# Order of TensorE's products in the z stage of an adapter + FFN kernel: products of 512 columns apart from products of 392

**Trace summary.** How to read it: one execution, slowest core, us unless ns; L and a number is a source line. 1 busy time by engine, 2 the same in 40 slices (tenths; PEclk the granted TensorE clock), 3 DMA queues, 4 the chain that set the end, 5 groups by cost and what they waited for, 6 DMA issues and landing times.

```text
span 74.0 us, 1112 instructions
## 1 busy us (share of the span) xinstructions
PE 68.9 (93%) x381; PEld 60.7 (82%) x381; DVE 46.0 (62%) x126; ACT 39.3 (53%) x88; POOL 9.3 (13%) x12
## 2 busy tenths in 40 slices
PE   5999999999999999999999999999999999999600
PEld 2389999999999999988888888888888888899500
DVE  0075609996499959899866373318195670818870
ACT  6365239975699534308328069571914619079500
POOL 1000000000000000000000089100603315060000
PEclk9999999999999999999999999999999999999999
DMA  0989999999995000003332500000306003030434
GB/s 8 297 251 312 340 397 326 414 416 403 385 387 194 3 0 0 4 9 142 85 112 87 127 15 0 0 0 0 146 6 260 18 31 120 0 142 0 154 129 142
DMA packets 5957, 10.85 MB, mean 147 GB/s; under 512 B 576, under 2 KB 2368, under 8 KB 5952
## 3 DMA queue, kind: packets, MB, share of 16 engines
q1 hardware_dynamic: 5952, 10.78, 41.3%
HBM read 8.16 MB, written 2.62 MB: 146 GB/s over the span
## 4 chain that ended last, share of the span: by engine, by line
PE 93%; DVE 2%; ACT 1%; DVEq 1%; issue 0%
PE ps L670 31%; PE ps L608 14%; PE ps L616 11%; PE ps L706 9%; PE ps L733 7%; PE ps L659 5%; PE ps L661 5%; PE ps L738 5%; PE ps L699 5%; DVE x_out L536 1%; ACT x_f L341 1%; DVE x_out L522 1%; DVEq L84 1%; DVE gamma L532 0%; DVEq L520 0%
## 5 line engine op out<-in xcount | busy, mean ns | idle before, releaser
L670 PE MATMUL ps<-MR,x 128*128 128x512 f32 (+1 forms) x84 | 18.8, 376 | 0.0
L670 PEld LDWEIGHTS ps<-MR,x 128*128 128x128 f32 x84 | 15.5, 188 | 2.6
L273 POOL TENSOR_TENSOR x_out<-x_out,z_b 128x512 f32<-128x512 f32 x7 | 9.0, 1294 | 56.5 <-DVE z_b L514 56.5
L425 DVE TENSOR_TENSOR fold<-fold_f,fold 128x384 fp32r<-128x384 f32 (+1 forms) x12 | 6.8, 601 | 7.6 <-ACT fold L279 7.4
L608 PE MATMUL ps<-fold 128*128 128x384 f32 x60 | 10.9, 334 | 0.0
L348 ACT ACTIVATE x_f<-z_b 128x512 f32<-128x512 f32 x7 | 4.4, 631 | 11.2 <-DVE z_b L514 11.1
L608 PEld LDWEIGHTS ps<-fold 128*128 128x128 f32 x60 | 10.3, 188 | 0.0
L616 PE MATMUL ps<-fold 128*128 128x256 f32 x60 | 9.2, 311 | 0.0
L616 PEld LDWEIGHTS ps<-fold 128*128 128x128 f32 x60 | 8.7, 214 | 0.5 <-ACT fold L279 0.3
L279 ACT ACTIVATE fold<-fold_f 128x384 fp32r<-128x384 f32 (+1 forms) x12 | 6.2, 553 | 5.4 <-DMA fold_f<-w_fold 5.4
L659 PE MATMUL ps<-MR,x 128*128 128x272 f32 x32 | 7.9, 288 | 0.0
(11 more groups left out here) (65 smaller groups left out, 81.2 us busy)
## 6 DMA issues: line engine op xcount, KB each, us to landing
x_f<-x SPq DMA_DIRECT2D x4, 512.0 KB, 9.5
x_out<-x_tok SPq DMA_DIRECT2D x2, 1024.0 KB, 13.4
out<-x_out SPq DMA_DIRECT2D x7, 256.0 KB, 2.0
fold_f<-w_fold SPq DMA_DIRECT2D x2, 640.0 KB, 7.5
fold_f<-w_fold SPq DMA_DIRECT2D x4, 192.0 KB, 3.4
fold_f<-w_fold SPq DMA_DIRECT2D x2, 256.0 KB, 3.5
blocks_dram<-blocks SPq DMA_DIRECT2D x2, 256.0 KB, 2.1
gt_f<-blocks_dram SPq DMA_DIRECT2D x8, 64.0 KB, 2.1
```

The lines of the kernel that those rows point to most:

```text
L273: pool.tensor_tensor(x_out[:, t, :], x_out[:, t, :], z_b[:, t % 3, :], ALU.add).then_inc(xz_done, 1)
L425: dve.tensor_tensor(lo, raw, hi.bitcast(F32), ALU.subtract).then_inc(lo_done, 1)
L670: return pe.matmul(ps[:, Z_BANKS[t % 3], cols], lhs, M_part(k, j, cols), start=(k == 0 and (i, j) == PRODUCTS[0]), stop=(k == KC and (i, j ...
```

**Old kernel.**

| | before |
|---|---|
| time, median of 3 runs | 75.01 us (74.95 to 75.95) |
| profiled execution, its own time / its span | 75.82 us / 74.0 us |
| PE busy, share of span | 68.9 us, 93% |
| VectorE (DVE) / ScalarE (ACT) / GpSimd (POOL) busy | 46.0 / 39.3 / 9.3 us |
| granted TensorE clock | full in all 40 slices |
| chain that ended last: PE / DVE / ACT | 93% / 2% / 1% of the span |
| z matmuls of x (L670), 84 | 18.8 us busy, mean 376 ns |
| z matmuls of gt (L670), 21 | 5.7 us busy, mean 395 ns |

**Reference program.**

```python
base = einsum('btd,od->bto', x, W)
gates = softmax(top2(x @ Wr.T + 5 * onehot(language)))         # 8 experts, 2 chosen
y = base + 2 * einsum('bter,bte,eor->bto', einsum('btd,erd->bter', x, A), gates, B)
z = y @ V.T + b                                                # the second layer
u = einsum('bsd,edr->ebsr', y, C)
m = einsum('ebsr,ero,e->bso', u, G, p)
gamma = minimum(0.5 * norm(z) / (norm(m) + 1e-6), 1.0)         # norms over the 512 outputs
out = x + z + gamma * m
```

**Modification.** TensorE's instruction order alone changes; the matmuls, their operands, their number and the other engines' programs stay the same. In each tile of z the 8 matmuls of 512 columns (`z_of_x_high`) stand in one run and the 4 of 392 (`z_of_x_low`) in another, and two tiles' runs of 392 stand side by side: tiles 0 and 1, 3 and 4, 5 and 6 (tile 2's low run stands behind tile 1's). To that end `m_tile(0)` stands between tile 3's high and low run, tile 4's low run stands ahead of `z_of_gated(3)`, and tile 6's low run ahead of `z_of_gated(5)`.

```diff
@@ -663,23 +663,40 @@
                                        start=False, stop=(k == KC - 1), skip_group_check=True)
                 mm.then_inc(hl_done, 1)
 
-            def z_product(t, k, i, j):
+            def z_product(t, k, i, j, first=False):
                 half = t // HT
                 lhs = x_part(half, i, k, tile_cols(t)) if k < KC else gt[:, half, i, tile_cols(t)]
                 cols = slice(RIDE, O) if k < KC and (i, j) == (LO, HI) else slice(0, O)
                 return pe.matmul(ps[:, Z_BANKS[t % 3], cols], lhs, M_part(k, j, cols),
-                                 start=(k == 0 and (i, j) == PRODUCTS[0]), stop=(k == KC and (i, j) == PRODUCTS[-1]),
-                                 skip_group_check=True)
-
-            def z_of_x(t):
+                                 start=first, stop=(k == KC and (i, j) == PRODUCTS[-1]), skip_group_check=True)
+
+            def z_begins(t):
                 if t >= 3:
                     pe.wait_ge(zb_done, t - 2)
                 if t == 0:
                     pe.wait_ge(M_lo_done, FOLD_BANKS)
                     pe.wait_ge(z_ride_done, 1)
+
+
+
+            def z_of_x_high(t, first):
                 for k in range(KC):
-                    for i, j in PRODUCTS:
-                        z_product(t, k, i, j)
+                    z_product(t, k, HI, HI, first=first and k == 0)
+                    z_product(t, k, HI, LO)
+
+            def z_of_x_low(t, first):
+                for k in range(KC):
+                    z_product(t, k, LO, HI, first=first and k == 0)
+
+            def z_high_low(t):
+                z_begins(t)
+                z_of_x_high(t, True)
+                z_of_x_low(t, False)
+
+            def z_low_high(t):
+                z_begins(t)
+                z_of_x_low(t, True)
+                z_of_x_high(t, False)
 
             def z_of_gated(t):
                 pe.wait_ge(gt_lo_done, t // HT + 1)
@@ -742,28 +759,34 @@
                 fold_chunk(k)
             h_and_logits(0)
             h_and_logits(1)
-            z_of_x(0)
-            z_of_x(1)
-            z_of_x(2)
+            z_low_high(0)
+            z_high_low(1)
+            z_low_high(2)
             u_of_x(0)
             z_of_gated(0)
             z_of_gated(1)
             z_of_gated(2)
             u_of_gated(0)
-            z_of_x(3)
+            z_begins(3)
+            z_of_x_high(3, True)
             m_tile(0)
+            z_of_x_low(3, False)
+            z_begins(4)
+            z_of_x_low(4, True)
             z_of_gated(3)
             m_tile(1)
             m_tile(2)
-            z_of_x(4)
+            z_of_x_high(4, False)
             z_of_gated(4)
             m_tile(3)
             u_of_x(1)
             u_of_gated(1)
-            z_of_x(5)
+            z_high_low(5)
+            z_begins(6)
+            z_of_x_low(6, True)
             z_of_gated(5)
             m_tile(4)
-            z_of_x(6)
+            z_of_x_high(6, False)
             z_of_gated(6)
             m_tile(5)
             m_tile(6)
```

**After the run.** New time over old: 1.0115, so slower.

| | before | changed |
|---|---|---|
| time, median of 6 runs | 75.12 us (74.95 to 75.95) | 76.31 us (75.78 to 76.57) |
| profiled execution, its own time / its span | 75.82 / 74.0 us | 76.42 / 74.6 us |
| first z matmul starts | 30.61 us | 30.60 us |
| `add_bias(5)` starts | 60.10 us | 60.80 us |
| last half of z added (the second `add_last_z`) starts | 70.24 us | 70.84 us |

The ratio is 1.0115, with a 95% interval of 1.0066 to 1.0164: slower, by about 1%.

The account below looks back on a forecast made before the run. The prediction took TensorE, busy for 93% of the span, to bound the kernel up to the last matmul. A 0.60 us delay at VectorE's end less TensorE's 0.1 us gain added 0.5 us to 75.0: 75.5 us, range 74.9 to 75.9.

Parts of the forecast that it names:

- the order of widths has almost no price of its own: TensorE's z matmuls: the rows show no price for alternating widths; separate runs gain at most 0.25 us over seven tiles.
- the sum's term: TensorE's gain from separating the widths in z's tiles, expected at about 0.1 us and subtracted from the delay.
- the split used before: Tile 3's 2.58 us: eight wide matmuls at 0.230 us take 1.84 us, leaving 0.74 us for four narrow, 0.185 us each.
- the first m tile, moved into tile 3, would not wait for u: TensorE in tile 3: m tile starts at 45.67 us, after u's low part is done at 45.35 us.
- tile 5's z would end 0.74 us later, and pass through both queues to the end but for 0.14 us of slack: Behind tile 6's four narrow matmuls: ScalarE and VectorE pass the delay to VectorE's end, about 0.60 us there.
- this adds 0.5 us to 75.0: Whole kernel: 0.60 us delay at VectorE's end less TensorE's 0.1 us gain, giving 75.5 us.
- it stays within 2%: Whole kernel's time against before: chance 0.94 within 2%, 0.02 faster and 0.04 slower by over 2%.
- The rival, a granted clock that falls to half in runs of wide matmuls: TensorE, one of seven tiles: eight wide matmuls take 3.7 us instead of 1.84, giving 77.3 us; over 2% slower, chance 0.04.

**Why the prediction was wrong.**

The main cause of the outcome: four narrow matmuls of tile 6 were put ahead of the last three matmuls of tile 5, so tile 5's z is complete 0.71 us later. ScalarE and VectorE had work queued behind it in fixed order up to the last addition, and only 0.10 us of slack at its end, so the last addition comes 0.61 us later, measured from the start of z. Moving that one block back, with all widths still separated, brought this distance back from 40.24 to 39.60 us (39.63 before) and the ratio to 0.9972; moving two copies on ScalarE, with TensorE's order as changed, brought it to 39.63 us and the ratio to 0.9977. Of the 1.19 us between the two medians 0.61 us is thus the change; the other 0.58 us is scatter between executions, as the median of the kernel before over 31 executions, 75.58 us instead of 75.12, bears out for most of it.

- **That the order of widths has almost no price of its own: right; the sum's term was too large.** The prediction allowed TensorE a gain of 0.1 us, for which its rows gave no reason. From the first z matmul to the m tile behind tile 6's z, TensorE took 33.27 us before (30.61 to 63.88) and 33.25 us after (30.60 to 63.85): 0.02 us. The cheaper narrow matmul (0.180 us in a run, 0.185 us by the split used before) was a matter of how the time was split: the wide ones in a run took 0.2325 us, not 0.230 us, a figure taken from three matmuls in 0.69 us, where 0.01 us of rounding is as large as the difference.
- **That the first m tile, moved into tile 3, would not wait for u: right.** It started at 45.68 us, forecast 45.67, and the low part of u, which VectorE computes for it, was done at 44.65 + 0.69 = 45.34 us.
- **That tile 5's z would end 0.74 us later, and pass through both queues to the end but for 0.14 us of slack: right in mechanism, nearly in size.** Measured 0.71 us less 0.10 us; four narrow matmuls took 0.72 us, not 0.74. Of the 0.14 us between the reciprocal's end and the next instruction, about 0.03 us is the handover that stands there in any case: after the change 70.65 + 0.16 = 70.81 us, and the next starts at 70.84. The forecast delay of 0.60 us was measured as 0.61.
- **That this adds 0.5 us to 75.0: the step that failed.** The delay was read from an execution that itself took 75.82 us, and was added to a median of three, 75.01 us, which lay at the low end of what the kernel before takes: in 31 executions its median was 75.58 us, from 74.94 to 76.00. With that base and the measured terms the sum is 75.58 + 0.61 = 76.19 us, and the changed kernel's medians were 76.31 and 76.34 us. Added to the execution that the rows came from, 75.82 + 0.60 is 76.42 us, and the profiled execution of the changed kernel took 76.42 us; that this fits to the hundredth is in part luck, since the two happened to start z within 0.01 us of each other, where other traces lie up to 0.75 us apart. The forecast thus lay 0.8 us below the measured 76.31 us: 0.57 us of this is the base, 0.11 us the change's own cost (0.61 us for the forecast 0.5, chiefly the gain that did not come), and the remaining 0.12 us scatter of the medians. The range, 74.9 to 75.9 us, left no room for a scatter of 1 us that the times of before already showed (74.95 to 75.95).
- **That it stays within 2%: right.** The forecast called for a loss of 0.5 us, 0.7%; the traces' 0.61 us is 0.8%, and the two comparisons of the changed kernel gave 1.2% and 0.6%.
- **The rival, a granted clock that falls to half in runs of wide matmuls: did not happen.** The clock read full in every slice, eight wide matmuls took 1.86 us, and the first three tiles, with 16 wide ones in one run, took 7.68 us for 36 matmuls, where they took 7.69 us before.

**What to carry to other kernels.**

When an engine's own order is rearranged at no cost to its pace, ask for each result that others wait for whether it now comes later, and follow it through the fixed queues of those engines down to the last instruction. An engine with 2 to 3 us of idle time can still pass on a delay of 0.7 us nearly in full, because the idle time lies before the late result and the queued work behind it; filling that idle time with work that was already ready (here two copies) takes the delay away again. And a difference read from a trace is to be added to that execution's own time, with the scatter between executions as part of the range.

**What the runs showed of the hardware.**

- **The fixed order of ScalarE and VectorE.** VectorE's bias addition for tile 6 started 0.70 us later although that tile's matmuls ended on time, because it stood behind instructions that waited for tile 5's z. The same page of the Trainium skill says, in "Architectural detail: the array is 16× 32×32, not 1× 128×128", that these two engines take their queues strictly first in, first out; by that rule, the trace agrees.
- **The first microseconds scatter by 0.7 us between executions of the same code.** 15 matmuls of 256 columns took 3.19 us in one trace and 2.46 us in another, with the granted clock read as 1.00 in both. Of the eight matmuls of 512 columns at the very start, the last seven followed one another every 0.43 us, which is 1.19 GHz for 512 columns: the level of 1.2 GHz, whatever the granted clock reads. The matmuls of 256 columns behind them started 0.21 us apart at first (1.2 GHz again) and 0.12 us apart later; they went over to the quicker pace at 6.20 to 6.39 us in three traces and by 4.62 to 4.96 us in three others. What decides between the two is not shown. The Trainium skill, "TensorE: Matmul & The Clock Gate", section "What you observe", says that this transition moves from run to run by about half a microsecond either way; the 1.2 us and more between the two groups of traces here is wider than that, and the measurement decides.
